# A graph layer whose source rows come by two ways: 13 middle tiles fetched row by row in place of 18

**Profile.** The page is one execution under the profiler, slowest core; times in us unless marked ns, Lnnn a source line. Parts: engine busy times, 40 slices in busy tenths (PEclk is TensorE's granted clock), DMA queues, the critical chain, the costliest instruction groups (busy, mean ns, idle before and its releaser), DMA issues.

```text
span 1556.8 us, 31507 instructions
## 1 busy us (share of the span) xinstructions
PE 1041.5 (67%) x6713; PEld 923.0 (59%) x6713; DVE 733.0 (47%) x2573; ACT 528.3 (34%) x1119; POOL 796.7 (51%) x822
## 2 busy tenths in 40 slices
PE   1377866847683768384868486838477747774878
PEld 0267756736573657273757376737467646664768
DVE  5465544525452555252545254525355534553444
ACT  2344433413331333142333243413233323342333
POOL 7636664635562655253655365635365636563550
PEclk9989998979896999697889798969698968897879
DMA  6623332313231333131323132313132313231320
GB/s 203 214 65 88 92 93 74 90 50 88 79 89 42 90 89 83 42 88 49 94 77 90 49 92 80 91 47 92 46 92 83 89 47 90 81 92 47 90 78 22
DMA packets 71124, 127.58 MB, mean 82 GB/s; under 512 B 18417, under 2 KB 44002, under 8 KB 70930
## 3 DMA queue, kind: packets, MB, share of 16 engines
q0 software_dynamic: 37920, 102.48, 23.1%
q1 hardware_dynamic: 17698, 16.04, 3.3%
q10 hardware_dynamic: 15312, 7.01, 1.6%
HBM read 115.86 MB, written 9.60 MB: 81 GB/s over the span
## 4 chain that ended last, share of the span: by engine, by line
SPq 59%; issue 32%; PE 3%; DMA 0%; DVE 0%; ACT 0%; DVEq 0%
SPq L526 50%; SPq L523 8%; PE agg_ps L1160 1%; PE win_ps L1148 1%; PE win_ps L1233 1%; DMA x_parts<-x_out 0%; DMA x_out<-x_parts 0%; PE win_ps L1186 0%; PE win_ps L1130 0%; PE win_ps L1237 0%; PE win_ps L1185 0%; DVE h_sb L935 0%; DVE y_sb L939 0%; DVE y_sum L942 0%; DVE y_mid L945 0%
## 5 line engine op out<-in xcount | busy, mean ns | idle before, releaser
L572 POOL DMA_INDIRECT rows<-x_parts,src x756 | 743.8, 984 | 700.6 <-PE win_ps L1148 401.3
L692 ACT COPY ring<-win_ps 128x451 f32 x831 | 464.7, 559 | 923.5 <-PE win_ps L1148 385.5
L1160 PEld LDWEIGHTS agg_ps<-ring,w 128*128 128x128 f32 x3936 | 613.0, 209 | 105.2 <-issue 56.8
L1160 PE MATMUL agg_ps<-ring,w 128*128 128x128 f32 x3936 | 624.2, 293 | 41.3 <-issue 40.4
L1148 PE MATMUL win_ps<-hot,rows 128*128 128x480 f32 x1614 | 590.4, 452 | 17.7 <-issue 14.6
L1028 DVE TENSOR_TENSOR ring<-ring,win_ps 128x41 f32 x831 | 187.3, 225 | 785.3 <-ACT ring L692 574.7
L896 DVE TENSOR_SCALAR hot<-iota,key_f 128x480 fp32r<-128x480 f16 x831 | 394.0, 474 | 3.8 <-issue 3.8
L1148 PEld LDWEIGHTS win_ps<-hot,rows 128*128 128x128 f32 x1614 | 268.9, 208 | 20.7 <-issue 15.6
L1130 PE MATMUL win_ps<-hot_node,hot_type 128*128 128x12 bf16 x831 | 87.3, 172 | 188.2 <-DVE ring L1028 87.4
L1130 PEld LDWEIGHTS win_ps<-hot_node,hot_type 128*128 128x128 bf16 x831 | 71.3, 102 | 231.7 <-issue 186.2
L1148 PE MATMUL win_ps<-hot,x_out 128*128 128x480 f32 x48 | 24.6, 608 | 240.3 <-DMA x_out<-x_parts 240.3
(11 more groups left out here) (94 smaller groups left out, 257.5 us busy)
## 6 DMA issues: line engine op xcount, KB each, us to landing
x_out<-x_parts SPq DMA_DIRECT2D x2314, 1.0 KB
rows<-x_parts,src POOLq DMA_INDIRECT x756
x_out<-x_parts ACTq DMA_DIRECT2D x640, 1.0 KB
x_parts<-x_out SPq DMA_DIRECT2D x6, 512.0 KB
x_parts<-ring SPq DMA_DIRECT2D x6, 512.0 KB
out<-out_sb ACTq DMA_DIRECT2D x48, 64.0 KB
x_blk<-x ACTq DMA_DIRECT2D x47, 64.0 KB
w<-relation_w SPq DMA_DIRECT2D x8, 320.0 KB
```

The lines of the kernel that those rows point to most:

```text
L572: pool.indirect_dma_start(rows[0:n, k].rearrange("p c d -> p (c d)").bitcast(F32), None, x_parts, bass.IndirectOffsetOnAxis(ap=src[0:n, t: ...
L692: nc.scalar.copy(ring[:, :, bass.ds(start + 1, WIN - 1)], win_ps[bank_of(t)][:, :, 1:WIN]).then_inc(copied, 1)
L1160: ins = nc.tensor.matmul(sums_of(c), w[:, r, :], ring[:, r, bass.ds(seg, BLOCK)], start=(r == 0), stop=(r == COLS - 1))
```

**Timings so far.**

| what | before |
|---|---|
| time, median of 3 runs | 1555.03 us (1554.72 to 1563.41) |
| the profiled execution's own time | 1558.61 us |
| its span | 1556.8 us |
| PE busy | 1041.5 us (67%) |
| DVE busy | 733.0 us (47%) |
| ACT busy | 528.3 us (34%) |
| POOL busy | 796.7 us (51%) |
| mean granted clock of PE, as a share of full speed | 0.861 |
| chain of work that ended last, by engine | SPq 59%, issue 32%, PE 3% |
| the line of it with the largest share | SPq L526, 50% |

**Computes.**

```python
seg = edge_dst * r + edge_type
S = segment_sum(h[edge_src], seg, num_segments=n * r).reshape(n, r, d)
cnt = segment_sum(ones, seg, num_segments=n * r).reshape(n, r)
agg = einsum('nrd,rdf->nf', S, relation_weights) + cnt @ rFeatures
h = agg * norm                       # norm = max(degree, 1) ** -0.5
h = relu(h + h @ loop_weight)
x = layernorm(x + h)
```

**Patch.** SP fetches 13 middle tiles in place of 18, from block 7 on and 3 or 4 blocks apart (10/3 on average) in place of block 6 on and 2 or 3 apart (41/17). The last tile stays SP's. POOL now gathers the five tiles that SP gives up, too. Buffers, order and all other code stay.

```diff
 ROW_TILE = 6
-BY_ROW = [(6 + j * 41 // 17) * TPB + ROW_TILE for j in range(18)] + [-(-E // P) - 1]
+BY_ROW = [(7 + j * 10 // 3) * TPB + ROW_TILE for j in range(13)] + [-(-E // P) - 1]
 BY_ROW_BUFS = 6
```

**After the run.** Run time went down by 12.6%.

With the change the kernel takes 1359.11 us (median of 10 runs, 1353.1 to 1362.67) where the kernel before took 1554.88 us (median of 10 runs, 1549.5 to 1563.41): a ratio of 0.8736, 95% interval 0.8713 to 0.8759. The profiled execution took 1352.45 us, its span is 1350.7 us, 206 us less than the span before.

A forecast was written before the change was run, and what follows sets the result against it. The prediction took SyncE's row-by-row fetches to bound the kernel, and expected the stalls to all but vanish: 1555 - 240 (stalls) - 25 (slow clock) + 20 (hidden waits) = 1310 us, range 1282 to 1370.

The forecast's parts named there:

- What bounds the kernel: SyncE's row-by-row fetches: 78.3 us per tile of 128 rows, TensorE idle 240.3 us in 17 stalls before such products.
- SyncE keeps up, just: SyncE's tiles: 89 us each, wanted every 85 us; 47 us lost over twelve steps against a lead of about 50 us.
- the net price of the stalls: TensorE's waits for SyncE's rows: 240 us taken off, 20 us put back for other engines' waits hidden by them.
- The clock, 25 us back: TensorE's products after a stall: some 1.5 us of slow clock per stall, 25 us in all to be regained.
- 20 us for waits that the stalls hide: Waits of the other engines, hidden by TensorE's stalls before the change: 20 us put against the gain.
- The strongest way to no gain: SyncE's rows slow to 1.19 us beside unbroken gathers, 152 us a tile, end near 2,080 us; slower by over 1%: 0.03.
- The five gathers: GpSimd's five more gathered tiles: cost it little, as it waits 401.3 us on TensorE.

**Why the prediction was right in the main and 49 us short.**

**What bounds the kernel: right.** The cause of the gain is that SyncE no longer sets the pace. Before, it took 78 us for a tile of 128 rows and was asked for one every 2.4 blocks, which is 64 us at the 26.5 us that a block takes without stalls; so TensorE stood idle for 240.3 us in 17 stalls until such rows landed. At 3.33 blocks apart no such wait is left. Two runs show it. With 92 rows in place of 128 in each of the old 18 tiles, and nothing given to GpSimd, the kernel took 1348.5 us. With the 13 tiles of the change put back at the old distance it took 1487.0 us, and TensorE waited 147.9 us for their rows.

**SyncE keeps up, just: right, but with no shortfall to cover.** The forecast put an estimated 0.70 us on a row without stalls and 85 us between tiles. SyncE would then have fallen behind by 47 us over twelve steps, and its early start of 50 us would barely have covered that. Measured were 0.689 us a row and 88.1 us from tile to tile, against 88.3 us between the products that need them, because a block took 26.5 us and not 25.6. The lead of some 58 us at the first of the 13 tiles was still there at the last, and no product waited for SyncE's rows. When ScalarE's row transfers were left out, SyncE's rows took 0.717 us, and 22.9 us of waits returned: the margin is thin.

**Forecast 1310 us, measured 1359 us: the step that failed is the net price of the stalls, 240 us less 20 us for the waits that they hide.** Of a forecast gain of 245 us 196 came. The profiled executions lie 206 us apart, and TensorE's time divides these by the forecast's own terms. Its stalls went in full, 240.3 us. Its busy time, in which the slow clock would show, fell by 9.6 us, not 25. Its other idle time grew by 44 us, not 20. So 240.3 + 9.6 - 43.8 = 206 us: the 20 us were 24 too few, the 25 us 15 too many. These 39 us, and the 10 us by which the profiled executions lie further apart than the medians, are the 49.

A stall's idle time is more than the kernel loses by it. TensorE runs ahead of ScalarE's copy and VectorE's add by some PSUM banks; when it stalls, these go on for a while. ScalarE's timeline in the kernel before, around a stall in which TensorE was idle for 20.98 us, up to 727.51, shows the difference:

```profile
707.46 0.57 ACT L692 COPY ring<-win_ps 128x451 f32 x1 [1.64 <-issue]
...
709.53 0.57 ACT L692 COPY ring<-win_ps 128x451 f32 x1 [0.81 <-remote]
...
710.32 0.54 ACT L692 COPY ring<-win_ps 128x451 f32 x1 [0.22 <-ACT ring L692]
...
730.45 0.57 ACT L692 COPY ring<-win_ps 128x451 f32 x1 [19.18 <-PE win_ps L1148]
```

TensorE had stopped at 706.5 us, but three more tiles were copied. From the last of them to the next copy is 20.13 us; the same step takes 1.77 us on average in the 24 blocks (of blocks 6 to 46) without a tile of SyncE's. By this measure the stall cost 18.4 us, not 21. Over all 18 tiles those steps sum to 238.8 us, and 18 x 1.77 = 32 us of that is ordinary: an estimated 207 us lost, not 240. Without these, the stretch from the copy of the tile that was SyncE's first to the last copy (211.5 to 1535.2 us before) would take 1323.7 - 207 = 1117 us; the changed kernel takes 1113.4 us for the same tiles (215.8 to 1329.2). So the whole gain of 206 us in span is that 207 and 3 us of faster pace, less 4 us of later start. The medians differ by 196 us.

**The clock, 25 us back: mis-sized.** In the stall the granted clock stood at 0.50 from 713 to 727 us, that is at 1.2 of 2.4 GHz, after the idleness had begun, and the first products were slow; the change lifted the mean to 0.924. But TensorE's busy time fell by only 9.6 us. Nor do the copies show 25 us: in the kernel before, the 16 steps after a tile of SyncE's took 25.1 us (17 blocks; the tile of block 47, near the end of the kernel, is left out), and the same steps of the 24 blocks without one 24.5 us, some 12 us in all, less sure than the 9.6 as single blocks differ by more than 1 us. Why slow products cost the copies so little is not shown.

**20 us for waits that the stalls hide: right in kind, less than half of the size.** TensorE's idle time, span less busy time, went from 515 to 319 us, 196 less, though 240.3 us of stalls were gone. The 44 us between are many small waits that grew: on the add from 87.4 to 103.5 us, before the products with the relation weights from 40.4 to 55.1, the rest in smaller ones.

**The strongest way to no gain, 1.19 us a row beside unbroken gathers: did not come.** It rested on six rows in 7 us, soon after a stall. Over 760 us of the changed kernel, 1,106 rows took 0.687 us each.

**The five gathers: cheap, not shown free.** The kernel with 92 rows in each of 18 tiles, with five gathers and 8 rows fewer, is 11 us quicker than the changed one in the medians, but the intervals of the two ratios overlap.

That a row takes 0.39 us while gathers stand still and 0.69 us beside them agrees with what the Trainium skill states in "DMA: Bandwidth & Descriptors", section "Issuing engines are not separate DMA queues": transfers issued by SyncE, ScalarE and GpSimd run on the same 16 engines and interleave. The 28 us that the kernel gained when SyncE fetched one row per tile fit that too; that nothing was gained when ScalarE left out its rows does not show it. The same page of the Trainium skill, in "Why a DMA increments its semaphore by 16 and not by 1", says that a transfer whose slowest dimension allows no split goes to one engine only, on this path the lowest-numbered. Two packets a row fit one engine (1,660 rows fewer were 3,320 packets fewer on SyncE's queue); no run here shows on which engine the rows ran.

What stays open is what sets the new pace of about 26.5 us a block. Leaving out nearly all of ScalarE's rows didn't move it as a whole, leaving out SyncE's moved it by 2%, and TensorE is busy 76% of the span. It is also open why SyncE's pace and the pace at which its tiles are wanted agree so closely: 88.1 and 88.3 us from tile to tile in the changed kernel, 63.8 and 63.8 us with 92 rows in each of the 18 tiles.

**What to carry to other kernels.**

A slow helper that works ahead is judged by a rate: what it needs for one piece, under the traffic that will be there, against the distance at which pieces are wanted; where it falls short, spacing the pieces out can be enough: here it brought 196 us with no engine made faster. Take the worth of a stall not from the idle time of the engine that stalls but from the step between outputs further down the chain, less the ordinary step: here 207 us against 240. And a rate read in a kernel that stalls is flattered by the stalls, for the helper catches up in them.

**What was not expected of the hardware.**

SyncE's pace for single rows of 1 KB varied widely with what ran beside it: 0.39 us a row in a stall, 0.62 us on average with 13 tiles at the old distance, where stalls and gathers take turns, 0.689 us with gathers that never stop for long. It was not quicker but slower, 0.717 us, in the kernel in which ScalarE sent 5 rows in place of 640; why is not shown.
